# A graph network on one core: the first stage written out batch by batch, with three state buffers and the moments of the next batch between the row copies

## The edit

The helper class of this front is taken out and its parts are written into the stage. x has three buffers in place of two, so three loads are issued ahead of the weights, and the load of batch b + 3 is issued when batch b has been normalised. The hardware loops are gone: every batch is written out on each engine. DVE takes the statistics of the next batch two tiles at a time after the row copies of tiles 0 to 3, their aggregates after tile 4, the scales after tile 5. ACT makes the deviation of the next batch at the end of its own batch, and waits for each tile's transpose and product of the batch before instead of for the whole batch.

```diff
-class Front:
...
-        f = Front(nc, ctx, "gp")
+        DEEP = 3
+        x = sb("gp_x", [P, DEEP, T, D])
+        stats = sb("gp_stats", [P, T, 6])
+        mv = sb("gp_mv", [P, 2, T, 2])
+        sd = sb("gp_sd", [P, T])
+        rstd = sb("gp_rstd", [P, 2, T])
+        shift = sb("gp_shift", [P, 2, T])
+        xn = sb("gp_xn", [P, T, D])
+        xt = sb("gp_xt", [P, T, D])
+        x_loaded = [sem(f"gp_x_loaded{q}") for q in range(DEEP)]
+        stats_made, mv_made, sd_made, rstd_made, shift_made, xn_made, turned, xt_made = (sem(s) for s in (
+            "gp_stats_made", "gp_mv_made", "gp_sd_made", "gp_rstd_made", "gp_shift_made", "gp_xn_made", "gp_turned", "gp_xt_made"))
...
+                def load(b):
+                    nc.sync.dma_start(x[:, b % DEEP, :, :], tiles_of(c.x_in, b)).then_inc(x_loaded[b % DEEP], 16)
+
                 sp.dma_start(dst_in[:, :, :], edges.rearrange("(j p) e -> p j e", p=P)[:, :, P:]).then_inc(dst_loaded, 16)
-                for p in range(2):
-                    f.load(sp, nc, c.x_in, p, p)
+                for b in range(DEEP):
+                    load(b)
                 sp.dma_start(w_ext[:, :, 0:HW], w["L0_gnn_W"].rearrange("(c p) n -> p c n", p=P)).then_inc(w_loaded, 16)
                 sp.dma_start(att[:, 0:1], w["L0_gnn_att_src"].rearrange("h (c one) -> (h c) one", one=1)).then_inc(w_loaded, 16)
                 sp.dma_start(att[:, 1:2], w["L0_gnn_att_dst"].rearrange("h (c one) -> (h c) one", one=1)).then_inc(w_loaded, 16)
-                for p in range(2):
-                    sp.sem_inc(rows_stored[p], 16)
-
-                def store(b, p):
-                    sp.wait_ge(rows_copied, 1 + (b + 1) * T)
-                    sp.sem_inc(f.passed, 1)
-                    nc.sync.dma_start(c.a_table.rearrange("(n p) d -> p n d", p=P)[:, bass.ds(b * T, T), :], rows[:, p, :, :]).then_inc(rows_stored[p], 16)
-
-                with sp.Fori(0, NB // 2 - 1) as pair:
-                    for p in range(2):
-                        sp.wait_ge(f.xn_made, (pair * 2 + p + 1) * T)
-                        sp.sem_inc(f.passed, 1)
-                        f.load(sp, nc, c.x_in, pair * 2 + p + 2, p)
-                        store(pair * 2 + p, p)
+                def store(b):
+                    sp.wait_ge(rows_copied, (b + 1) * T)
+                    nc.sync.dma_start(tiles_of(c.a_table, b), rows[:, b % 2, :, :]).then_inc(rows_stored[b % 2], 16)
+
+                for b in range(NB - 2):
+                    if b + DEEP < NB:
+                        sp.wait_ge(xn_made, (b + 1) * T)
+                        load(b + DEEP)
+                    store(b)
...
+                for b in range(NB - 2, NB):
+                    store(b)
                 for p in range(2):
-                    store(NB - 2 + p, p)
-                for p in range(2):
-                    sp.wait_ge(rows_stored[p], 16 + 16 * (NB // 2))
+                    sp.wait_ge(rows_stored[p], 16 * (NB // 2))
...
-                def work(b, pair, p, more):
-
-                    f.scales(dve, nc, b, p)
-                    if more:
-                        f.moments(dve, nc, b + 1, pair + p, 1 - p)
-                    dve.wait_ge(rows_stored[p], 16 * pair + 16)
+                def stats_of(b, lo, hi):
+
+                    dve.wait_ge(x_loaded[b % DEEP], 16 * (b // DEEP + 1))
+                    if b:
+                        dve.wait_ge(mv_made, b)
+                    for i in range(lo, hi):
+                        op = v.bn_stats(stats[:, i, :], x[:, b % DEEP, i, :])
+                    if hi == T:
+                        op.then_inc(stats_made, 1)
+
+                def moments(b):
+
+                    dve.wait_ge(stats_made, b + 1)
                     for i in range(T):
-                        dve.wait_ge(projected, 1 + b * T + i + 1)
-                        v.tensor_copy(rows[:, p, i, :], c.bank[2 + i % 2][:, 0:A_ROW])
-                        op = v.tensor_copy(c.dst_score[:, bass.ds((b * T + i) * HEADS, HEADS)], c.bank[2 + i % 2][:, A_ROW:A_ROW + HEADS])
-                        op.then_inc(rows_copied, 1)
+                        op = v.bn_aggr(mv[:, b % 2, i, :], stats[:, i, :])
+                    op.then_inc(mv_made, 1)
+
+                def scales(b):
+
+                    dve.wait_ge(sd_made, b + 1)
+                    v.reciprocal(rstd[:, b % 2, :], sd[:, :]).then_inc(rstd_made, 1)
+                    dve.wait_ge(rstd_made, b + 1)
+                    v.scalar_tensor_tensor(shift[:, b % 2, :], mv[:, b % 2, :, 0], -1.0, rstd[:, b % 2, :], ALU.mult, ALU.mult).then_inc(shift_made, 1)
+
+                def work(b):
+
+                    if b >= 2:
+                        dve.wait_ge(rows_stored[b % 2], 16 * (b // 2))
+                    for i in range(T):
+                        dve.wait_ge(projected, b * T + i + 1)
+                        v.tensor_copy(rows[:, b % 2, i, :], c.bank[2 + i % 2][:, 0:A_ROW])
+                        n = b * T + i
+                        v.tensor_copy(c.dst_score[:, n * HEADS:(n + 1) * HEADS], c.bank[2 + i % 2][:, A_ROW:A_ROW + HEADS]).then_inc(rows_copied, 1)
+                        if b + 1 < NB:
+                            if i < 4:
+                                stats_of(b + 1, 2 * i, min(2 * i + 2, T))
+                            if i == 4:
+                                moments(b + 1)
+                            if i == 5:
+                                scales(b + 1)
 
                 count_tiles()
-                f.moments(dve, nc, 0, 0, 0)
+                stats_of(0, 0, T)
+                moments(0)
+                scales(0)
                 fold_weights()
                 rank_tiles()
-                work(0, 0, 0, True)
+                work(0)
                 name_steps()
-                work(1, 0, 1, True)
-                work(2, 1, 0, True)
+                work(1)
+                work(2)
                 place_edges()
-                work(3, 1, 1, True)
+                work(3)
                 keep_places()
-                work(4, 2, 0, True)
+                work(4)
                 keep_sources()
-                work(5, 2, 1, True)
-                with dve.Fori(3, NB // 2 - 1) as pair:
-                    for p in range(2):
-                        work(pair * 2 + p, pair, p, True)
-                for p in range(2):
-                    work(NB - 2 + p, NB // 2 - 1, p, p == 0)
+                for b in range(5, NB):
+                    work(b)
 
             @block.scalar
             def _(act):
-                prime(act, f.xt_made)
-                with batches(act) as pair:
-                    for p in range(2):
-                        b = pair * 2 + p
-                        f.scalar(act, nc, c, b, p, projected)
+                def deviation(b):
+
+                    act.wait_ge(mv_made, b + 1)
+                    nc.scalar.activation(sd[:, :], mv[:, b % 2, :, 1], ACT.Sqrt, bias=c.eps[:, 0:1]).then_inc(sd_made, 1)
+
+                deviation(0)
+                for b in range(NB):
+                    act.wait_ge(shift_made, b + 1)
+                    for i in range(T + 1):
+                        if i < T:
+                            if b:
+                                act.wait_ge(turned, (b - 1) * T + i + 1)
+                            nc.scalar.activation(xn[:, i, :], x[:, b % DEEP, i, :], ACT.Identity,
+                                                 bias=shift[:, b % 2, i:i + 1], scale=rstd[:, b % 2, i:i + 1]).then_inc(xn_made, 1)
+                        if i >= 1:
+                            if b:
+                                act.wait_ge(projected, (b - 1) * T + i)
+                            act.wait_ge(turned, b * T + i)
+                            nc.scalar.copy(xt[:, i - 1, :], c.bank[(i - 1) % 2][:, 0:D]).then_inc(xt_made, 1)
+                    if b + 1 < NB:
+                        deviation(b + 1)
...
-                def project(b, p):
+                def project(b):
 
                     for i in range(T + 1):
                         if i < T:
-                            f.tensor(pe, nc, c, b, p, i)
+                            pe.wait_ge(xn_made, b * T + i + 1)
+                            if b * T + i >= 2:
+                                pe.wait_ge(xt_made, b * T + i - 1 if i else b * T)
+                            for ch in range(2):
+                                op = nc.tensor.transpose(c.bank[i % 2][:, ch * P:(ch + 1) * P], xn[:, i, ch * P:(ch + 1) * P], c.ident[:, :])
+                            op.then_inc(turned, 1)
                         if i >= 1:
                             k = i - 1
-                            pe.wait_ge(f.xt_made, 1 + b * T + i)
-                            pe.wait_ge(rows_copied, 1 + b * T + max(k - 1, 0))
+                            pe.wait_ge(xt_made, b * T + i)
+                            if b * T + k >= 2:
+                                pe.wait_ge(rows_copied, b * T + max(k - 1, 0))
```

(37 more changed lines are left out.)

## The program it belongs to

```python
def _layernorm(x, axis=-1, eps=1e-05):
    m = jnp.mean(x, axis=axis, keepdims=True)
    v = jnp.var(x, axis=axis, keepdims=True)
    return (x - m) / jnp.sqrt(v + eps)
...
            h = (x @ W).reshape(n, h_, c_)
            a_src = jnp.einsum('nhc,hc->nh', h, att_src)
            a_dst = jnp.einsum('nhc,hc->nh', h, att_dst)
...
    x = x + _L0_gnn_ref(_layernorm(x, axis=-1), edge_index, L0_gnn_W, L0_gnn_att_src, L0_gnn_att_dst, L0_gnn_bias, L0_gnn_Wp, L0_gnn_bp)
```

## Baseline

| | us |
|---|---|
| time, median of three runs | 6913.83 (6913.38 to 6917.39) |
| the profiled execution | 6925.87 |
| its span | 6924.1 |
| last product copied in this stage (start of the copy) | 196.18 |
| first transfer of the next stage issued | 200.95 |
| PE busy, whole span | 4804.1 (69%) |
| DVE busy, whole span | 4378.5 (63%) |
| POOL busy, whole span | 3887.9 (56%) |

### Profiler output for the unedited kernel

The page is one execution under the profiler, slowest core; times in us unless marked ns, Lnnn a source line. Parts: engine busy times, 40 slices in busy tenths (PEclk is TensorE's granted clock), DMA queues, the critical chain, the costliest instruction groups (busy, mean ns, idle before and its releaser), DMA issues. The chain is left out here.

```text
span 6924.1 us, 103387 instructions
## 1 busy us (share of the span) xinstructions
PE 4804.1 (69%) x22307; PEld 3520.7 (51%) x22308; DVE 4378.5 (63%) x15777; ACT 2365.6 (34%) x5002; POOL 3887.9 (56%) x3787
## 2 busy tenths in 40 slices
PE   5577777777777549968746666666666643389999
PEld 5455455545555436747623343344334333278888
DVE  5576777677767668845566666666666656544444
ACT  4333333333333215524522333233233334322222
POOL 0677777777777320001177777777777735434444
PEclk8555555555555579979967777777777765599999
DMA  3322222222222352225434333443343446444444
GB/s 115 84 58 58 59 58 58 58 59 58 58 58 58 79 150 83 93 91 171 149 103 107 106 106 107 107 107 106 107 107 106 107 118 212 147 76 67 68 68 63
DMA packets 470539, 649.11 MB, mean 94 GB/s; under 512 B 116180, under 2 KB 355477, under 8 KB 470069
## 3 DMA queue, kind: packets, MB, share of 16 engines
q0 software_dynamic: 173680, 387.99, 24.3%
q1 hardware_dynamic: 296493, 257.73, 12.4%
HBM read 497.63 MB, written 147.77 MB: 93 GB/s over the span
## 5 line engine op out<-in xcount | busy, mean ns | idle before, releaser
L696 POOL DMA_INDIRECT ea_rows<-a_table,ea_src_now x1664 | 1606.8, 966 | 655.1 <-issue 470.0
L696 POOL DMA_INDIRECT eb_rows<-b_table,eb_src_now x1664 | 1601.3, 962 | 566.9 <-issue 475.0
L943 PE MATMUL bank<-ea_msg,ea_hot 128*128 128x136 f32 x3328 | 1136.0, 497 | 85.6 <-DVE ea_msg L820 83.8
L943 PE MATMUL bank<-eb_rows,eb_hot 128*128 128x257 f32 x3328 | 1068.3, 457 | 82.9 <-DVE eb_hot L824 82.0
L943 PEld LDWEIGHTS bank<-ea_msg,ea_hot 128*128 128x128 f32 x3328 | 880.9, 329 | 206.5 <-issue 103.7
L842 DVE TENSOR_TENSOR b_sums<-b_sums,bank 128x257 f32 x1664 | 704.2, 423 | 232.4 <-PE bank L943 196.7
L842 DVE TENSOR_TENSOR a_sums<-a_sums,bank 128x136 f32 x1664 | 489.6, 294 | 390.9 <-PE bank L943 346.4
L943 PEld LDWEIGHTS bank<-eb_rows,eb_hot 128*128 128x128 f32 x3328 | 584.2, 213 | 269.9 <-issue 111.1
L2204 POOL DMA_INDIRECT out<-ex_y,ex_token x212 | 350.9, 1655 | 522.5 <-DVE ex_y L2298 506.4
L824 DVE TENSOR_SCALAR eb_hot<-ramp_row,eb_place,eb_weight 128x128 f32<-128x128 f32 x1664 | 571.4, 366 | 22.7 <-ACT eb_weight L866 22.7
L853 ACT ACTIVATE eb_away<-bank,minus_ramp 128x512 f32<-128x512 f32 x416 | 286.0, 687 | 704.2 <-PE bank L890 704.2
(11 more groups left out here) (499 smaller groups left out, 8058.0 us busy)
## 6 DMA issues: line engine op xcount, KB each, us to landing
ex_xs<-routed SPq DMA_DIRECT2D x212, 129.5 KB, 2.1
ea_rows<-a_table,ea_src_now POOLq DMA_INDIRECT x1664
eb_rows<-b_table,eb_src_now POOLq DMA_INDIRECT x1664
swt<-st_swt SPq DMA_DIRECT2D x14, 1792.0 KB
hp_swt<-swt SPq DMA_DIRECT2D x14, 1792.0 KB
b_table<-hp_rows SPq DMA_DIRECT2D x14, 903.0 KB, 6.7
fr_h<-b_table SPq DMA_DIRECT2D x14, 903.0 KB
x_gp<-x SPq DMA_DIRECT2D x14, 896.0 KB, 5.2
```

What stands on the lines that cost most here:

```text
L696: nc.gpsimd.indirect_dma_start(rows[:, p, s, :], None, table, bass.IndirectOffsetOnAxis(ap=src_now[:, p, s:s + 1], axis=0)).then_inc(gathe ...
L943: nc.tensor.matmul(ring[k % Q][:, 0:width], hot[:, k // Q % 2, k % Q, :], rhs, start=True, stop=True).then_inc(summed, 1)
```

## Measured

Change in run time: -0.64%.

| | before | after |
|---|---|---|
| time, median (us) | 6916.08 (6 runs, 6913.38 to 6920.15) | 6871.26 (6 runs, 6868.33 to 6875.1) |
| ratio to before | | 0.9936, 95% interval 0.9925 to 0.9948 |
| shift start of batch 6 | 109.29 | 90.87 |
| shift start of batch 13 | 187.51 | 143.32 |
| last row copy starts | 196.18 | 150.41 |

A forecast was written before the change was run, and what follows sets the result against it. The stage was taken as bound by a chain through ACT, PE and DVE from one batch's shift to the next. Savings of 10 + 14 - 2.7, about 21.5 us, gave 6892 us, range 6880 to 6902.

The forecast's parts named there:

- That x would be waited for no longer: Second half of the normalise-and-project stage: with three buffers, DVE's wait for x (4.70 us, more often 2 to 3) should go.
- What remains per batch, 9.5 and then 9.7 us: Seven batches after shift 6: 9.5 us each without the x wait, 9.7 with PE's lower clock, from 11.2; saves about 10.
- The 3.47 us: Within each batch: time from the shift to the first row copy, taken as 3.47 us of the 9.5.
- The drop: PE's fall to its lower clock after the gap at each batch's start, expected to remain; per batch 9.7 us taken, not 9.5.
- The batches among the schedule's blocks, 14 us less 2.7 at the start: Batches 0 to 5: shift ready before the schedule's DVE blocks, 14 us less up to shift 6; later weights cost 2.7.
- the price of the third load: Stage start: the third x load, 896 KB more ahead of the weights, delays PE's first transpose by about 2.7 us.
- The end of the stage: Last two batches: the schedule's stores overlap them as before, so no time was added to the sum.
- The strongest way to the other side: PE at lower clock, batches 10.6 to 11 us, crowded DMA queues, weights 5 us late: about 6916 us; no separate chance.

## Afterwards

### Why the prediction was wrong

**The main cause.** The kernel became 44.8 us faster (ratio 0.9936, 0.9925 to 0.9948), and the cause is the spreading of the next batch's moments between the row copies. The changed stage (the front) ended 42.2 us earlier, at 159.1 us in place of 201.3, by the start of the next stage's first DVE instruction. With two buffers of x, the written-out code and the new waits, but the moments in a block ahead of the row copies, it ended at 195.1 us; with the moments spread, and still two buffers, at 158.5, 36.6 us earlier. A third buffer on top of the spread gave nothing (159.1). With the moments in a block the third buffer was worth 17.7 us (195.1 to 177.4), and the spread on top of it another 18.3 (177.4 to 159.1): the spread covers what the buffer gives, and the buffer only half of what the spread gives. Writing out and the finer waits account for the 6.2 us between 201.3 and 195.1.

**That x would be waited for no longer: right, but for another reason than was given.** The prediction gave this to the third buffer. With the spread order two buffers are enough: DVE waited 0.2 us for x in the whole stage, 7.53 us per batch against 7.49 with three, 6875.63 us (ratio 0.9934). The first spread statistic asks for x after the first row copy, 2.9 us after the shift, where the block asked right after it; and the block had waited 2.5 us per time (19.9 us in 8 times with the block and two buffers). The third buffer helps only the block order, by 17.7 us.

**What remains per batch, 9.5 and then 9.7 us: the step that failed.** The prediction added up what a batch takes, from its shift (DVE's last scale for it) to the next one's, once the wait for x is gone, and held that PE would go on dropping to its lower clock at each batch's start. Measured were 7.49 us. The terms, from one batch of the new kernel: shift to the batch's first row copy 2.65 us for 3.47; from there to the end of the aggregates 4.21 us for 5.06 (the five row copies with their second pieces took 1.33 us from start to start, 0.27 each and not 0.42, while the statistics, 2.32 us, and the aggregates, 0.56, were as read); from there to the shift 0.61 us for 1.0; and no 0.2 us for the clock. The 3.47 us was read from a batch that began at PE's lower clock (granted clock 0.54 in these 3.47 us; its first products took 1.27 us, in the new kernel 0.73). So 1.0 of the 2.2 us by which 9.7 was too long is the clock's. The drop did not remain: the granted clock was 1.00 from 80 to 140 us, where it had been 0.78 to 0.88. In the kernel with the block and three buffers, equal batches took 7.65 us at 1.00 and 9.0 at 0.81. PE now stands 1.09 us once per batch, at its first transpose; before it stood once or twice per batch, for 1.0 to 3.7 us each time. The Trainium skill says of this, in "TensorE: Matmul & The Clock Gate", Part 1, that "the default state is throttled, and activity releases the throttle"; the trace agrees as far as the two levels and the busier PE go. Why some batches of the kernel with the block fell to 0.81 and others did not, with the same work and the same stand of 1.40 us ahead of it, stays open. So seven batches saved 25.8 us (78.2 to 52.5), not 10.

**The batches among the schedule's blocks, 14 us less 2.7 at the start: too small, and the reason was half of it.** The shift of batch 6 came 18.4 us earlier (109.29 to 90.87), not 11.3. PE's start, which waits for the weights, came 1.91 us later (14.35 to 16.26) for 2.7; against the same kernel with only two loads ahead of the weights (13.73) it was 2.5, so the price of the third load was read about rightly. The reason given for the 14 was that the shift would be ready before the schedule's blocks. That alone is worth nothing: with the scales put there and the moments still in a block, the shift of batch 6 came at 107.36, against 106.57 without. What counts is that DVE's first act after its block is a row copy. With 2.9 us of moments first, it took 10.1 us from the end of the longest block to the next shift, with the spread 4.8. PE had stood 4.74 us in the one and then ran at a granted clock of 0.55; in the other it had stood 1.86 us and ran at 1.00. That the longer stand brought the lower clock was not tried by itself.

**The end of the stage: a term put at nothing.** The prediction had the schedule's stores overlap the last batches as before. The compute got ahead of the transfers: the next stage began 8.7 us after the last row copy started, against 5.1 before. In that stretch the transfers were still moving 159 GB/s, against 92 before (about 1.4 MB in place of 0.5), and SyncE waited 6.4 us for the last stores of rows, against 3.0. The windows of the kernel before and of the new one, from the start of the last row copy to the start of the next stage:

```profile
196.18:201.30 5.12, 0.00 (x0) 0.00 (x0) 0.16 (x3) 0.00 (x0) 0.00 (x0) 0.86 0.31 92
```

```profile
150.41:159.08 8.67, 0.00 (x0) 0.00 (x0) 0.36 (x2) 0.00 (x0) 0.00 (x0) 0.71 0.54 159
```

This took 3.6 us back, while the last batch gave 1.6. The sum is 18.4 + 25.8 + 1.6 - 3.6 = 42.2 us. The 2.6 us between that and 44.8 were not tracked down; the interval of the ratio (36 to 52 us) is wider than that. Against the forecast of 21.5 us, the batches from 6 on gave 15.8 us more, those before 7.1 more.

**The strongest way to the other side** was PE at its lower clock throughout, each batch as long as before (put at 10.6 to 11 us, where the rows before have 11.2). The opposite came.

### What to carry to other kernels

Where an in-order engine both drains a producer's banks and prepares the next batch, put the preparation between the drains, a piece after each, rather than ahead of them: here that took away the producer's stall and the wait for late data, and TensorE kept its higher clock. Price such a change by distances between starts in a stretch without stalls and at the clock that the new order will have, since a batch read from a stalled stretch overstates what PE and the handovers take; here 9.7 us against 7.49. Before adding a buffer, see whether a later demand for the data does the same.

### What the runs showed that was not expected

- **Writing out loops made a later, unchanged loop slower.** With only the front's loops written out, that front ended 1.9 us earlier, but the next stage took 2142.6 us in place of 2123.9. At each turn of that stage's loop DVE's first instruction came 3.9 us late in place of 2.8 (94.4 us in 24 turns, 70.2 in 25), and the kernel took 6939.1 us, ratio 1.0025. The new kernel, also written out, has 2125.9 us and again 70.2 us in 25 turns there (first DVE instruction and last scan of that stage):

```profile
L727 DVE TENSOR_TENSOR_SCAN ea_out_f<-ea_pen_f,ea_in_f x52: 420/421/421, 206.3 to 2285.0; 1x132 f32<-1x132 f32 x52
L668 DVE MEMSET ea_pen_f<- x1: 62/62/62, 159.1 to 159.1; 1x4 f32 x1
```

The block order with two buffers has 2118.6 us (195.1 to 2313.7). The Trainium skill says in "Runtime: NRT & Kernel Launch", Instruction fetch mechanics, that a taken branch to code outside the few pages held leads to a fetch of the target before the engine goes on. The rows agree in kind: the idle time has no releaser but the issue, stands at the loop's first instruction, and between 240 and 2280 us the instruction queue moved 149 packets, against 126 in the kernel before and 127 in the new one. That the place of the loop in the code is what changed was argued and not tried: no run moved it by itself.
- **PE's lower clock flips from batch to batch in one kernel.** With the block and three buffers, four batches in a row with the same instructions took 7.65, 9.05, 7.65 and 9.00 us (granted clock 1.00, 0.81, 1.00, 0.81), though PE had stood 1.40 us ahead of each.
- **Table loads of 1.28 us each were worth nothing** where x was waited for: batches 6 to 13 took 11.17 us each with three of them among the seven and 11.18 without.
